# A two-pass WKV recurrence: the receptance gate moves into the backward pass, the variance onto TensorE

### What does this kernel compute?

```python
k = jnp.einsum('btc,dc->btd', xs, Wk)
v = jnp.einsum('btc,dc->btd', xs, Wv)
r = jnp.einsum('btc,dc->btd', xs, Wr)
real_w = -jnp.exp(w_decay)
x_fwd = wkv_scan(real_w, u, k, v)
x_bwd = jnp.flip(wkv_scan(real_w, u, jnp.flip(k, 1), jnp.flip(v, 1)), 1)
x_bi = 0.5 * (x_fwd + x_bwd)
h = jax.nn.sigmoid(r) * x_bi
mu = jnp.mean(h, axis=-1, keepdims=True)
var = jnp.var(h, axis=-1, keepdims=True)
h = (h - mu) * jax.lax.rsqrt(var + LN_EPS) * ln_g + ln_b
out = jnp.einsum('btc,dc->btd', h, Wo)
```

### Which lines change?

In the backward stage TensorE also projects r, into the PSUM half that held k, once b has been made from it. The two PSUM buffers now change roles from chunk to chunk. ScalarE makes tanh(r/2) from it and stores it through `tg_d`; sigmoid(r) is (1 + tanh(r/2))/2, and the factor is absorbed in the epsilon of the variance. A request for the table set with Ln and Exp follows each tanh. The reciprocal of the denominator (Ln, Exp) moves one step later and in front of the eviction of v. The store of b of a chunk moves one step earlier, in front of the gate's store.

In the forward stage the projection of r, its Exp, clamp, Ln and Exp and the load of x for it go away; `tg` is loaded, and one operation computes (tg + 1) * rc. The variance is finished on TensorE by a product of the squared mean with a negative identity, added to the mean of squares in PSUM. The order on ScalarE changes: the inverse deviation and the square come before fb.

```diff
 # wkv_backward
-        pk = st.ps("pk", [128, 3, CH])
-        pv = st.ps("pv", [128, 3, CH])
+        ps = [st.ps(f"p{h}", [128, 3, CH]) for h in range(2)]
...
 # sync
                 if has(n):
-                    wait(sp, v_done, n - 1)
+                    wait(sp, r_done, n - 1)
                     own_wait(sp, passed)
                     tile_loads(sp, xt[:, h], x1, pair, bass.ds(chunk(n) * CH, CH), loaded[h])
-                if has(n, 2):
-                    sp.wait_ge(bv_done, n - 1)
+                if has(n, 1):
+                    sp.wait_ge(bv_done, n)
                     own_wait(sp, passed)
-                    sp.dma_start(rows_of(bb_d, chunk(n - 2)), bb[:, h].rearrange("p a b t -> p (a b t)")).then_inc(b_stored[h], 16)
+                    sp.dma_start(rows_of(bb_d, chunk(n - 1)), bb[:, 1 - h].rearrange("p a b t -> p (a b t)")).then_inc(b_stored[1 - h], 16)
+                    sp.wait_ge(tg_done, n)
+                    own_wait(sp, passed)
+                    sp.dma_start(rows_of(tg_d, chunk(n - 1)), flat(tg[:, 1 - h])).then_inc(g_stored[1 - h], 16)
...
 # tensor
                 pe.wait_ge(loaded[h], 64 * (t + 1))
-                wait(pe, b_done, n)
-                project(nc, pk, wk, xt[:, h]).then_inc(k_done, 1)
                 wait(pe, vv_done, n)
-                project(nc, pv, wv, xt[:, h]).then_inc(v_done, 1)
+                project(nc, ps[h], wk, xt[:, h]).then_inc(k_done, 1)
+                wait(pe, tg_done, n)
+                project(nc, ps[1 - h], wv, xt[:, h]).then_inc(v_done, 1)
+                pe.wait_ge(b_done, n + 1)
+                project(nc, ps[h], wr, xt[:, h]).then_inc(r_done, 1)
...
 # scalar, behind b and fac of chunk n
+                if has(n, 2):
+                    act.wait_ge(dn_done, n - 1)
+                    wait(act, y_done, n - 2)
+                    nc.scalar.activation(rc[:, :, :], dn[:, :, 0, :], ACT.Ln).then_inc(ln_done, 1)
+                    act.wait_ge(ln_done, n - 1)
+                    nc.scalar.activation(flat(rc[:, :, :]), flat(rc[:, :, :]), ACT.Exp, scale=-1.0).then_inc(rc_done, 1)
+                if has(n):
                     act.wait_ge(v_done, n + 1)
                     for tile in range(3):
-                        last = nc.scalar.activation(bb[:, h, tile, 1, :], pv[:, tile, :], ACT.Identity, bias=vb[:, tile:tile + 1])
+                        last = nc.scalar.activation(bb[:, h, tile, 1, :], ps[1 - h][:, tile, :], ACT.Identity, bias=vb[:, tile:tile + 1])
                     last.then_inc(vv_done, 1)
+                    act.wait_ge(r_done, n + 1)
+                    wait(act, g_stored[h], 16 * t)
+                    for tile in range(3):
+                        last = nc.scalar.activation(tg[:, h, tile, :], ps[h][:, tile, :], ACT.Tanh, bias=rb[:, tile:tile + 1], scale=0.5)
+                    last.then_inc(tg_done, 1)
+                    act.preload_act_table_set("natural_log_exp_and_others")
                     act.wait_ge(f_done, n + 1)
                     act.wait_ge(b_done, n + 1)
                     act.wait_ge(bv_done, n + 1)
...
-                if has(n, 1):
-                    act.wait_ge(dn_done, n)
-                    wait(act, y_done, n - 1)
-                    nc.scalar.activation(rc[:, :, :], dn[:, :, 0, :], ACT.Ln).then_inc(ln_done, 1)
-                    act.wait_ge(ln_done, n)
-                    nc.scalar.activation(flat(rc[:, :, :]), flat(rc[:, :, :]), ACT.Exp, scale=-1.0).then_inc(rc_done, 1)
...
 # wkv_forward, sync
                 if has(n):
-                    wait(sp, r_done, n - 1)
-                    own_wait(sp, passed)
-                    tile_loads(sp, xt[:, h], x1, pair, bass.ds(n * CH, CH), x_loaded[h])
...
+                    wait(sp, h_done, n - 2)
+                    own_wait(sp, passed)
+                    sp.dma_start(flat(tg[:, g]), rows_of(tg_d, n - 1)).then_inc(g_loaded[g], 16)
...
 # tensor
-                if has(n):
-                    pe.wait_ge(x_loaded[h], 64 * (t + 1))
-                    wait(pe, er_done, n)
-                    project(nc, pr, wr, xt[:, h]).then_inc(r_done, 1)
                 if has(n, 3):
+                    pe.wait_ge(msq_done, n - 2)
+                    mm(pq[:, :], minus[:, :], msq[:, :], start=False, stop=True, skip_group_check=True).then_inc(var_done, 1)
...
                 if has(n, 2):
                     pe.wait_ge(hsq_done, n - 1)
-                    wait(pe, var_done, n - 2)
-                    average(pq, hsq).then_inc(st_done, 1)
+                    wait(pe, lv_done, n - 2)
+                    average(pq, hsq, False).then_inc(st_done, 1)
...
 # scalar: now ahead of fac and fb of chunk n; lv reads PSUM
+                if has(n, 3):
+                    act.wait_ge(var_done, n - 2)
+                    nc.scalar.activation(lv[:, :], pq[:, :], ACT.Ln, bias=eps[:, 0:1]).then_inc(lv_done, 1)
...
+                if has(n, 2):
+                    act.wait_ge(h_done, n - 1)
+                    wait(act, st_done, n - 2)
+                    nc.scalar.activation(flat(hsq[:, :, :]), flat(hh[:, h]), ACT.Square).then_inc(hsq_done, 1)
...
-                if has(n, 1):
-                    act.wait_ge(cl_done, n)
-                    nc.scalar.activation(flat(sg[:, g]), flat(sg[:, g]), ACT.Ln, bias=onev[:, 0:1]).then_inc(lsg_done, 1)
-                    act.wait_ge(lsg_done, n)
-                    nc.scalar.activation(flat(sg[:, g]), flat(sg[:, g]), ACT.Exp, scale=-1.0).then_inc(sg_done, 1)
...
-                if has(n):
-                    act.wait_ge(r_done, n + 1)
-                    wait(act, h_done, n - 1)
-                    for tile in range(3):
-                        last = nc.scalar.activation(sg[:, h, tile, :], pr[:, tile, :], ACT.Exp, bias=nrb[:, tile:tile + 1], scale=-1.0)
-                    last.then_inc(er_done, 1)
...
 # vector
-                if has(n, 3):
-                    dve.wait_ge(msq_done, n - 2)
-                    dve.wait_ge(st_done, n - 2)
-                    wait(dve, lv_done, n - 3)
-                    nc.vector.tensor_tensor(var[:, :], pq[:, :], msq[:, :], ALU.subtract).then_inc(var_done, 1)
-                if has(n, 1):
-                    dve.wait_ge(er_done, n)
-                    nc.vector.tensor_scalar(flat(sg[:, g]), flat(sg[:, g]), 2.0 ** 60, None, ALU.min).then_inc(cl_done, 1)
...
-                    dve.wait_ge(sg_done, n - 1)
+                    dve.wait_ge(g_loaded[h], 16 * t)
                     wait(dve, o_done, n - 3)
-                    nc.vector.tensor_tensor(flat(hh[:, h]), flat(rc[:, :, :]), flat(sg[:, h]), ALU.mult).then_inc(h_done, 1)
+                    nc.vector.scalar_tensor_tensor(flat(hh[:, h]), flat(tg[:, h]), 1.0, flat(rc[:, :, :]), ALU.add,
+                                                   ALU.mult).then_inc(h_done, 1)
```

More of the change, by code:

```diff
@@ L1271, in carry, with wkv_backward @@
     dve.wait_ge(carried, m + 1)
-def wkv_backward(nc, pair, x1, stat1, wkt, wvt, decay, bonus, bb_d, y_d, mx_d):
+def wkv_backward(nc, pair, x1, stat1, wkt, wvt, wrt, decay, bonus, bb_d, y_d, tg_d, mx_d):
     with Stage(nc, f"wb{pair}") as st:
@@ L1281, in wkv_backward @@
         wv = st.sb("wv", [128, WN])
+        wr = st.sb("wr", [128, WN])
         sc = st.sb("sc", [128, 3, 2])
@@ L1287, in wkv_backward @@
         vb = st.sb("vb", [128, 3])
+        rb = st.sb("rb", [128, 3])
         xt = st.sb("xt", [128, 2, 3, CH])
@@ L1294, in wkv_backward @@
         yb = st.sb("yb", [128, 2, 3, CH])
+        tg = st.sb("tg", [128, 2, 3, CH])
         s = st.sb("s", [128, 2, 3])
@@ L1305, in wkv_backward @@
         loaded = [st.sem(f"loaded{h}") for h in range(2)]
+        g_stored = [st.sem(f"g_stored{h}") for h in range(2)]
         b_stored = [st.sem(f"b_stored{h}") for h in range(2)]
         y_stored = [st.sem(f"y_stored{h}") for h in range(2)]
-        (k_done, v_done, maxed, m_done, s_max, d_done, b_done, f_done, vv_done, bv_done, fb_done, carried, scanned, dn_done, ln_done,
+        (k_done, v_done, r_done, tg_done, maxed, m_done, s_max, d_done, b_done, f_done, vv_done, bv_done, fb_done, carried, scanned, dn_done, ln_done,
          rc_done, y_done, mx_stored) = map(
-            st.sem, ("k_done", "v_done", "maxed", "m_done", "s_max", "d_done", "b_done", "f_done", "vv_done", "bv_done", "fb_done",
+            st.sem, ("k_done", "v_done", "r_done", "tg_done", "maxed", "m_done", "s_max", "d_done", "b_done", "f_done", "vv_done", "bv_done", "fb_done",
                      "carried", "scanned", "dn_done", "ln_done", "rc_done", "y_done", "mx_stored"))
@@ L1321, in _ @@
             tile_column(sp, eu, bonus.rearrange("(c a) -> c a", a=1), vectors)
-            sp.wait_ge(cleared, 2)
+            sp.wait_ge(cleared, 3)
             load_weight(sp, wk, wkt, weights)
             load_weight(sp, wv, wvt, weights)
+            load_weight(sp, wr, wrt, weights)
             def step(n, h, t):
                 if has(n):
-                    wait(sp, v_done, n - 1)
```

(107 more changed lines are left out.)

### What does the profiler show before the change?

One profiled execution on the slowest core, in us unless ns is written; L12 is line 12 of the kernel. 1 busy time (PEld: TensorE's weight loads), 2 busy tenths in 40 slices (PEclk: granted clock), 3 DMA queues, 4 the chain that ended last, 5 costly groups with the idle time before them and its releaser, 6 DMA issues. The chain is left out here.

```text
span 7190.7 us, 80281 instructions
## 1 busy us (share of the span) xinstructions
PE 5477.3 (76%) x24890; PEld 2259.0 (31%) x24890; DVE 5516.6 (77%) x4405; ACT 2783.6 (39%) x3511; POOL 349.1 (5%) x553
## 2 busy tenths in 40 slices
PE   0999999799999567356555777767759986775988
PEld 0333333333333367233332222222212222221222
DVE  6333333899999787788886666679979997997998
ACT  0222222111111477111111000036659994566998
POOL 0100100000000000222221000000000000000000
PEclk9999999899999778677777778778879998887999
DMA  8565564999999998799997999945557764555775
GB/s 301 177 199 182 189 196 159 265 275 267 279 270 270 234 234 212 178 252 253 249 248 183 253 267 269 268 157 202 200 179 250 245 210 157 193 196 198 241 252 182
DMA packets 1189809, 1615.51 MB, mean 225 GB/s; under 512 B 85252, under 2 KB 905157, under 8 KB 1159877
## 3 DMA queue, kind: packets, MB, share of 16 engines
q1 hardware_dynamic: 847301, 1314.23, 60.9%
q10 hardware_dynamic: 314880, 201.39, 10.0%
q0 software_dynamic: 27520, 98.54, 5.3%
HBM read 1006.55 MB, written 607.33 MB: 224 GB/s over the span
## 5 line engine op out<-in xcount | busy, mean ns | idle before, releaser
L508 PE MATMUL dw_p<-dw_it,dw_tt 128*128 128x512 f32 x2304 | 1026.5, 607 | 120.9 <-DVE dw_tt L424 83.1
L547 DVE SCALAR_TENSOR_TENSOR dw_vo<-dw_vi,keep_wv,dw_vo 128x2048 f32<-128x2048 f32 x384 | 903.1, 2352 | 13.6
L842 PE MATMUL bc_p<-bc_z,bc_wc 128*32 128x256 f32 x9216 | 574.3, 415 | 395.2 <-DVE bc_z L881 395.2
L320 PE MATMUL pw_p<-pw_xh,pw_wlo 128*112 128x512 f32 x1536 | 693.7, 601 | 186.3 <-POOL pw_xh L274 186.3
L881 DVE STREAM_TRANSPOSE bc_z<-bc_xp 128x1536 f32<-128x1536 f32 x256 | 711.3, 2847 | 151.9 <-DMA bc_xp<-d 151.4
L1090 PE MATMUL ap_p<-ap_vt,ap_pw 96*96 96x512 f32 x1024 | 594.0, 746 | 178.1 <-DMA ap_xt<-in_x 175.1
L508 PEld LDWEIGHTS dw_p<-dw_it,dw_tt 128*128 128x128 f32 x2304 | 442.1, 193 | 705.4 <-issue 673.1
L525 ACT ACTIVATE dw_ot<-dw_p 128x512 f32<-128x512 f32 x384 | 215.9, 599 | 931.3 <-PE dw_p L508 683.7
L375 DVE COPY pw_ut<-pw_p 112x512 f32<-112x512 f32 x384 | 247.3, 686 | 379.5 <-PE pw_p L326 377.4
L842 PEld LDWEIGHTS bc_p<-bc_z,bc_wc 128*32 128x32 f32 x9216 | 319.2, 119 | 650.4 <-issue 485.1
L820 ACT ACTIVATE bc_xt<-bc_p 128x256 f32<-128x256 f32 x384 | 147.4, 384 | 871.5 <-PE bc_p L842 871.5
(11 more groups left out here) (316 smaller groups left out, 8483.5 us busy)
## 6 DMA issues: line engine op xcount, KB each, us to landing
u<-pw_ut SPq DMA_DIRECT2D x64, 2240.0 KB, 12.7
dw_it<-u SPq DMA_DIRECT2D x192, 512.0 KB, 10.9
d<-dw_ot ACTq DMA_DIRECT2D x192, 512.0 KB, 12.1
gr_qk<-d SPq DMA_DIRECT2D x128, 768.0 KB, 9.1
bb_d<-wb_bb SPq DMA_DIRECT2D x64, 1536.0 KB, 5.1
wf_bb<-bb_d SPq DMA_DIRECT2D x64, 1536.0 KB, 7.8
bc_xp<-d SPq DMA_DIRECT2D x256, 288.0 KB, 12.0
bc_xp<-d POOLq DMA_DIRECT2D x256, 288.0 KB, 9.8
```

The costliest lines, as they stand in the source:

```text
L320: mm(pt[m % NBANK][e][:, :], wlo[:, wm], xh[:, h, 2 * e, cols], start=True, stop=False, skip_group_check=True)
L508: mm = nc.tensor.matmul(po[c][:, :].rearrange("p (b w) -> p b w", b=B), tt[:, h, 3 * c + dx, 0:H], it[:, h, B * c:B * (c + 1), dx:dx + W], ...
L547: nc.vector.scalar_tensor_tensor(vo[:, h], src, w, vo[:, h], ALU.mult, ALU.add).then_inc(tapped, 1)
L842: mm = nc.tensor.matmul(po[q % NBANK][32 * c4:32 * c4 + 32, :, :], wc[:, c, dx, :, :].rearrange("p j r -> p (j r)"), z[:, h, c, :, dx:dx + ...
```

### What were the times without the change?

| what | value |
| --- | --- |
| time of the profiled execution | 7192.32 us |
| its span | 7190.7 us |
| VectorE busy | 5516.6 us (77%) |
| TensorE busy | 5477.3 us (76%) |
| ScalarE busy | 2783.6 us (39%) |
| backward pass, 5097.84 to 5113.69 us: start of one scan to the start of the next | 15.85 us |
| 5200 to 5640 us: VectorE, TensorE, ScalarE busy | 397.24, 329.66, 350.23 us of 440 |
| 5640 to 6200 us: VectorE, TensorE, ScalarE busy | 494.12, 446.75, 410.66 us of 560 |
| granted TensorE clock in 4700 to 5200 us, 5640 to 6200 us | 0.80, 0.89 of full speed |

### What was predicted before the run?

The prediction took both passes to be bound by VectorE, chunk after chunk. From 7195 us it took 100 us for the forward pass and added 13 us for backward slips: about 7108 us, range 7062 to 7170.

### Did it help?

The edit saved 1.1% of the run time.

The kernel after takes 7112.7 us (median of 4 runs, 7102.16 to 7126.15) against 7194.98 us for the kernel before, timed beside it: a ratio of 0.989, 95% interval 0.9874 to 0.9907. The span of the profiled execution goes from 7190.7 to 7109.3 us, 81.4 us less.

A forecast was written before the change was run, and what follows sets the result against it.

The forecast's parts named there:

- 1.45 us a chunk from VectorE, 93 us over 64 chunks: Forward pass: without clamp (949 ns) and variance subtraction (669 ns), VectorE saves some 1.45 us a chunk, about 93 us.
- neither takes over: Forward pass: ScalarE loses three sigmoid passes and TensorE a projection, so neither becomes the limit; no time of its own.
- the 29.6 us of waits in front of the subtraction: Forward pass, VectorE: the removed variance subtraction's waits, 29.6 us in all, should mostly go too.
- 100 us for the forward pass: Whole forward pass: the gain counted, with about 93 us of it from the two removed VectorE operations.
- a third projection, a tanh and two table loads for nothing: Backward pass: the added TensorE and ScalarE work fits into idle time; 0.2 us a chunk allowed for slips.
- the 0.6 us of the prediction: Backward chunk, ScalarE: fb was expected to end about 0.6 us before the scan needs it.
- The allowance of 13 us for the backward pass: Backward loop: 0.2 us a chunk for slips, 13 us in all, added to the forecast time.
- The strongest way to the other side: Backward chain b to fb overruns the period: 2 us more a chunk, 128 us, about 7225 us; slower given 0.07.

### Why was the prediction right?

**The main cause.** The change gained 81 us of span because it took two operations, 949 and 669 ns, out of every forward chunk on VectorE, which was at 99% there; and it could cash them in full because it took the sigmoid's passes off ScalarE in the same chunk, which was at 96%. The forward period, from one scan to the next, fell from 19.14 to 17.70 us, 83.4 us from first to last scan over both pairs. Both halves are shown. With equally large operations put back on VectorE in the changed kernel, the time was 7202.1 us beside 7194.4 us for the kernel before: the whole gain gone, although ScalarE and TensorE kept their relief. With the two operations alone taken from the kernel before, the time was 7139.7 us: 50 of the 83 us between the scans, and then ScalarE was full, 490.9 of 497.9 us, with its instructions following each other every 18.40 us a chunk without a gap. In that chunk the sigmoid's three passes take 4.70 us from start to start; without them ScalarE needs an estimated 13.7 us of the 17.70, and 355.7 of 460 us, 77%, is what it was busy after the change.

**Forward, 1.45 us a chunk from VectorE, 93 us over 64 chunks.** Right in the step, a little high in the sum. The prediction took VectorE's start-to-start distances, not the busy times (1.62 us), as in the trace neighbouring operations overlap by about 0.1 us. Medians give 1.44 us. Two stages of 32 chunks have 62 distances between scans, though, and the first two of each stage gained 0.4 us together and not 2.9, so that 83.4 us came.

**Forward, "neither takes over", meaning that neither ScalarE nor TensorE becomes the limit.** Right about the kernel after, where the square of h and fb, the scaled input of the scan, fit: fb ended at 5701.95 us and VectorE wanted it at 5702.54, 0.6 us later. But the reason given was too light. It read ScalarE's losses as spare time on top of a spare engine and did not say that ScalarE had been full too. A chunk of ScalarE's timeline before the change, packed from the first of these rows to the second, was there to be read, and ScalarE's 39% over the whole kernel hid it:

```profile
5699.14 1.57 ACT L1658 ACTIVATE wf_sg<-wf_sg,wf_onev 128x1536 f32<-128x1536 f32 x1
...
5717.69 1.57 ACT L1658 ACTIVATE wf_sg<-wf_sg,wf_onev 128x1536 f32<-128x1536 f32 x1
```

For the VectorE half of the change alone, the 93 us of this sum would have said 7102 us and missed the 7139.7 us measured by 38 us.

**Forward, the 29.6 us of waits in front of the subtraction "should mostly go".** Wrong as said. Those four waits lay at the ends of the forward stages, behind the last scan, where few chunks are left to overlap. After the change the normalization waits there for the inverse deviation, 27.8 us in four waits, where it had waited 7.8 us, and the reciprocal costs another 6.1 us of waiting: 33.9 us where it was 37.4. The ends of the forward stages, from the last scan on, became 8.9 us shorter. The sum did not use the 29.6 us: 100 less 93 leaves 7 us for them, which is near the 8.9 by luck and not by the reason given. The prediction's 100 us for the forward pass was 92.3 us (83.4 and 8.9), without the set-up.

**Backward, a third projection, a tanh and two table loads for nothing.** Right. The period stayed at 15.86 us, and first to last scan grew by 1.2 us a stage, 2.4 us in all. TensorE's three projections fit: the granted clock was 1.00 in a stretch of steady chunks, where it had been 0.82, and from the start of k to the start of v it was 4.83 us. On ScalarE the loads, 1283 ns each, were free: without them first to last scan took 489.5 us a stage instead of 490.0. fb ended 1.9 us before VectorE wanted it (5112.06 against 5113.96 us), more than the 0.6 us of the prediction. Part of this is that b, the exponential of k less its maximum, starts 2.3 us behind the start of the maximum instead of 3.0, as the reciprocal no longer stands in front of it on ScalarE; the rest stays open. These are ScalarE's rows of the chunk, kernel after, from the eviction of v to fb:

```profile
5102.53 1.83 ACT L1410 ACTIVATE wb_bb<-wb_p,wb_vb 128x512 f32<-128x512 f32 x3
5104.38 1.28 ACT L1415 ACT_TABLE_LOAD   x1
5105.67 1.84 ACT L1415 ACTIVATE wb_tg<-wb_p,wb_rb 128x512 f32<-128x512 f32 x3
5107.54 1.28 ACT L1417 ACT_TABLE_LOAD   x1
5108.83 3.23 ACT L1423 ACTIVATE wb_fb<-wb_bb,wb_fac 128x1024 f32<-128x1024 f32 x3
```

The Trainium skill, ScalarE: Activation LUTs, section What ACT_TABLE_LOAD costs, has 1283 ns for a load and some 1380 ns of drain, 2.66 us for every switch. On the load itself this trace agrees to the nanosecond. It does not show the drain: ScalarE's instruction before the load ended at 5104.36 us, the load began at 5104.38 us and the tanh at 5105.67, 1.29 us later, and the second load began 0.03 us after the tanh ended. By the Trainium skill's figure the two switches would be an estimated 5.3 us a chunk. The measurement decides: 2.6 us.

**Set-up, not in the sum.** The prediction had no term for moving the r weights to the other stage. Backward set-up grew by 26.5 us and forward set-up shrank by 20.4 us: 6 us net. The first chunks show where the backward part comes from. In the first pair the third weight's loads and its bias put the first maximum 7.9 us later, and the second chunk's k, which came right behind v before, now stands behind the first chunk's r as well, another 4.8 us. The allowance of 13 us for the backward pass covered the 6 us by luck, being meant for slips in the loop, which were 2.4 us. The total, 82 us less where some 87 were forecast, is so near because the forward pass brought 8 us less and the set-up cost 6 more, while the slips took 11 less than allowed.

**The strongest way to the other side** was that the backward chain of b, r projection, table load, tanh, table load and fb would not fit into a period, because r started late or at the lower clock. It did not come about: r's projection began 0.92 us behind v at the higher clock, 1.12 us for its first two matmuls, and fb was ready 1.9 us early. The slack was not large: the rival asked for 2 us a chunk beyond the period.

### What carries over to other kernels?

Before counting an operation saved on the engine that holds a loop, read the second-fullest engine in a window of steady chunks of that loop, not in the page's totals: the saving ends where that engine packs. Work moved to a stage that another engine holds was free here as long as it fitted into the idle time of the engines that got it, table loads included, but its set-up and its place in the first chunks were paid, 26.5 us against 20.4 us saved on the other side. Look where a wait that appears only a few times with a long maximum lies: here it belonged to the ends of the pipeline and came back under another name.

### What did the runs show of the hardware beside that?

More work made TensorE faster. In the backward pass the granted clock rose from 0.82 to 1.00 when a third projection filled the idle 3.60 us of each chunk, and the k projection went from 6.29 to 4.83 us. In the forward pass the opposite happened, 0.96 to 0.89: TensorE had lost a projection and idled 262.5 us in all before the mean's product, where it had been 137.8 us. With only the two VectorE operations gone, TensorE's work unchanged and the chunk shorter, it was 1.00. This is a TensorE row of the kernel after, timeline of the forward stage:

```profile
5714.65 2.07 PE L1592 MATMUL wf_pm<-wf_hh,wf_oneb 128*128 128x512 f32 x2 [3.29 <-DVE wf_hh L1738]
```

The pair took 2.07 us, at the lower of the clock's two levels, against 1.12 us for such a pair in the backward rows above, where 0.59 and 0.92 us of idle time stood in front. It cost nothing here, as VectorE held the chunk at 17.70 us.
